# Row scatters of a window-attention and expert kernel: all 50 of a pass behind attention, with their positions computed ahead of the convolution's additions

## The diff under test

`LATE` is the number of a pass's scatters that are issued in the pass's own conv and norm stages; the other `NG - LATE` are left for the next attention stage. It goes from 28 to `NG`, which is 50. GpSimd then issues 25, regroups the next images and issues 25 more, and none in attention. The seven operations of `place` move from behind the convolution's eight additions to ahead of them.

```diff
-LATE = 28
+LATE = NG
...
             aim(i)
+            place(i)
             dve.wait_ge(o_done.h, o_done.upto(i, UNITS))
             for n in range(8):
                 dve.wait_ge(conv_mm.h, conv_mm.upto(i, n // 2 + 1))
                 lo = HCH * (n % 2) + 8 * (n // 2)
                 nc.vector.tensor_tensor(xo[:, :, lo:lo + 8], bank(n % 4).rearrange("p (n k) -> p n k", k=8),
                                         xo[:, :, lo:lo + 8], ALU.add).then_inc(conv_done.h, 1)
-            place(i)
```

## What the kernel has to compute

```python
qkv = xw.reshape(b, hw, C) @ qkv_w.T + qkv_b          # windows of 7 x 7
v = ALPHA * v + shortcut
attn = softmax(einsum('bnqd,bnkd->bnqk', q, k) * HD ** (-0.5))
x_spa = einsum('bnqk,bnkd->bnqd', attn, v)
x_spa = 0.25 * (x_spa + c3 + c5 + c7)                 # three depthwise convolutions of v
xo = BETA * x_spa + shortcut2
xo = THETA * (silu(xo @ ffn_in_w.T) @ ffn_out_w.T) + xo
x = layernorm(xo) * ln_g + ln_b
...
t = t + rnn(layernorm(t), W_ih, W_hh, b_ih, b_hh)     # h = tanh(xp_t + h @ W_hh.T) over 512 steps
...
probs = softmax(xt @ Wr + br); top_p, top_idx = top_k(probs, 2)
h = gelu(einsum('end,edh->enh', xe, W1) + b1)
y = einsum('enh,ehd->end', h, W2) + b2
out = (weights[:, :, None] * sel).sum(axis=1)
```

## Baseline

| what | before |
|---|---|
| median time, lowest, highest | 5114.53 us, 5110.45, 5128.03 |
| the profiled execution: its own time, its span | 5129.76 us, 5128.0 us |
| granted clock of TensorE, mean | 0.895 |
| busy: PE, PEld, DVE, ACT, POOL | 77%, 50%, 54%, 44%, 47% |
| chain that ended last, by engine | PE 53%, another core or an unknown queue 12%, DVE 12%, issue 11%, ACT 6% |
| scatters (L761, POOL) | 857, mean 985 ns, 844.0 us busy |
| DMA of instructions, q8 and q14 | 480 packets, 6.02 MB |

### Its profile

How to read it: one execution, slowest core, us unless ns; L and a number is a source line. 1 busy time by engine, 2 the same in 40 slices (tenths; PEclk the granted TensorE clock), 3 DMA queues, 4 the chain that set the end, 5 groups by cost and what they waited for, 6 DMA issues and landing times.

```text
span 5128.0 us, 94193 instructions
## 1 busy us (share of the span) xinstructions
PE 3971.2 (77%) x30788; PEld 2582.8 (50%) x30788; DVE 2765.8 (54%) x7397; ACT 2274.1 (44%) x4310; POOL 2406.5 (47%) x2873
## 2 busy tenths in 40 slices
PE   5887788877878778788787788852878778787786
PEld 3564554645546456465564554621444444444443
DVE  4563554645546456355463554632666666666665
ACT  2344343443434434444344343430555555555554
POOL 3344533444435444353344532443566656665656
PEclk9899998988989889899898998975989889988888
DMA  4011110211102112011021110201222222222211
GB/s 91 21 44 29 36 33 25 51 31 33 34 26 51 30 32 49 26 38 32 27 49 30 36 32 26 50 16 35 58 60 60 58 60 61 61 60 58 59 50 28
DMA packets 491094, 216.05 MB, mean 42 GB/s; under 512 B 364367, under 2 KB 452420, under 8 KB 490614
## 3 DMA queue, kind: packets, MB, share of 16 engines
q1 hardware_dynamic: 434518, 156.84, 12.9%
q0 software_dynamic: 56096, 53.18, 3.2%
HBM read 91.50 MB, written 90.00 MB: 35 GB/s over the span
## 4 chain that ended last, share of the span: by engine, by line
PE 53%; another core or an unknown queue 12%; DVE 12%; issue 11%; ACT 6%; SPq 2%; POOL 1%; DMA 1%; ACTq 1%; POOLq 1%; DVEq 0%
PE banks L2000 9%; PE banks L2011 6%; PE banks L1639 4%; PE banks L1670 3%; DVE mx L1161 3%; PE banks L1916 2%; PE banks L1652 2%; DVE probs L1165 2%; PE banks L1757 2%; PE banks L1733 2%; PE banks L1758 2%; PE banks L1747 2%; PE banks L1990 2%; PE banks L1701 2%
## 5 line engine op out<-in xcount | busy, mean ns | idle before, releaser
L823 POOL DMA_INDIRECT out_y<-orow,ids x896 | 931.6, 1040 | 647.4 <-issue 621.8
L761 POOL DMA_INDIRECT rows_scratch<-rows,pos_u x857 | 844.0, 985 | 732.1 <-issue 637.5
L2000 PE MATMUL banks<-xs,wst 128*128 128x512 f32 x1792 | 558.4, 462 | 290.9 <-ACT xs L1050 169.4
L729 POOL TENSOR_SCALAR k_heads<-k_sb,const 128x392 f32<-128x392 f32 x516 | 298.7, 591 | 837.7 <-issue 768.3
L1057 ACT ACTIVATE g<-banks,bst 128x512 f32<-128x512 f32 x896 | 585.6, 687 | 203.8 <-PE banks L2000 84.5
L867 ACT ACTIVATE probs<-probs 128x392 f32<-128x392 f32 x512 | 272.8, 536 | 828.4 <-DVE probs L1165 802.2
L2000 PEld LDWEIGHTS banks<-xs,wst 128*128 128x128 f32 x1792 | 375.7, 221 | 390.2 <-ACT xs L1050 213.3
L1639 PE MATMUL banks<-k_heads,q_diag 128*128 128x196 f32 x2048 | 474.1, 353 | 18.4 <-issue 16.3
L740 POOL TENSOR_SCALAR v_heads<-v_tok,const 128x256 f32<-128x256 f32 x516 | 254.5, 514 | 483.3 <-DVE v_tok L1154 479.8
L2011 PE MATMUL banks<-g,w2st 128*64 128x512 f32 x1792 | 449.4, 623 | 0.0
L1551 DVE TENSOR_TENSOR weighed<-banks,rl 128x512 f32<-128x512 f32 x224 | 154.3, 689 | 494.8 <-remote 349.7
(11 more groups left out here) (247 smaller groups left out, 7129.1 us busy)
## 6 DMA issues: line engine op xcount, KB each, us to landing
v_all<-v_tok SPq DMA_DIRECT2D x1032, 32.0 KB
rl<-rows_scratch SPq DMA_DIRECT2D x224, 136.0 KB
w2st<-in_W2pair SPq DMA_DIRECT2D x224, 128.0 KB
x_in<-in_x SPq DMA_DIRECT2D x272, 98.0 KB
rows_scratch<-pad SPq DMA_DIRECT2D x16, 1632.0 KB, 6.8
out_y<-orow,ids POOLq DMA_INDIRECT x896
rows_scratch<-rows,pos_u POOLq DMA_INDIRECT x857
rows_scratch<-pad SPq DMA_DIRECT2D x1, 4352.0 KB, 16.2
```

The costliest lines, as they stand in the source:

```text
L729: last = nc.gpsimd.tensor_scalar(k_heads[:, c % 2, :, h, :], k_sb[:, 0], headmask[:, h:h + 1], 1.0, ALU.mult, ALU.mult)
L761: nc.gpsimd.indirect_dma_start(rows_dram, bass.IndirectOffsetOnAxis(ap=pos_u[held, col:col + 1], axis=0), rows[held, col, :], None, bounds ...
L823: nc.gpsimd.indirect_dma_start(out_rows, bass.IndirectOffsetOnAxis(ap=ids[:, k % 4, r:r + 1], axis=0), orow[:, k % 4, r, :], None, bounds_ ...
L2000: last = mm(bank(j), wst[:, k % 2, side, part, 128 * m:128 * m + 128], xs[:, k % 2, :], start=(part == 0), stop=(part == 1))
```

## Expected

The prediction took TensorE to bound the pass where the change acts. Its terms, -135 + 192 + 24 - 17 = +64 us, were rounded down to +45 us, giving 5160 us, range 5020 to 5290 us.

## On the chip

New time over old: 1.0824, so slower.

The changed kernel takes 5551.07 us, the median of ten runs (5537.57 to 5560.21), against 5127.47 us for the kernel before beside it. The ratio is 1.0824, with a 95% interval of 1.0807 to 1.0841: 8% slower. The profiled execution spans 5533.2 us, against 5128.0 us.

The account below looks back on a forecast made before the run.

Parts of the forecast that it names:

- the positions ahead of the additions: Convolution: seven short VectorE operations between a finished bank and its addition make TensorE wait, 1.5 us a pass, +24 us.
- 12 us a pass for 22 more scatters in the norms: Norms: 22 scatters moved in from attention lengthen two bursts from 14 to 25, 16 times, +192 us.
- attention's gain: Attention: without 22 scatters, five or six chunks get about 1.8 us back each, some 9 us a pass, -135 us.
- the end of the first phase: First phase's end: row transposes and routing chain no longer wait behind late scatters, about 17 us go.
- GpSimd has the room: Conv and norms: GpSimd's own 69 us fit there, where it idles 45 us before the change.
- The rival of the prediction: Norms hide added scatters at 5 us a pass, attention gives 9 back: 5070 or 5000 us; chance of faster 0.31.

## Looking back

### Why the prediction was wrong

The change moved 22 scatters of a pass, which GpSimd had issued in fours among its attention work, into the same pass's convolution and norms, where all 50 now follow in two closed bursts of 25, and it computed their positions ahead of the convolution's additions instead of behind. The prediction was 5160 us with a range of 5020 to 5290 us; the kernel took 5551.07 us, against 5127.47 us before: slower, as forecast, but by 424 us, not by 45. That the direction came out is in part luck. It rested on the norms, priced at +192 us, and they grew by 91 us; the step that made the kernel slow was priced at +24 us. (The sum of its terms was +64 us, taken as +45 without a reason; either is far off.)

**The main cause.** A closed burst of scatters (one each 1.28 us, 0.30 us between them, no wait) nearly stops TensorE within some 10 us and leaves VectorE and ScalarE idle for waits that the profile can't name, and the change put the first burst beside the convolution. That stage went from 9.0 to 43.1 us a pass, +546 us over 16 passes; TensorE fell by degrees to one matmul in 1.4 us, with 376.2 us of unexplained issue gaps against 0.3 before. The same kernel with the scatters held until the additions were done had a convolution of 11.1 us, and as both bursts then fell on the norms, 5359.49 us in all. With a wait of GpSimd for each scatter's descriptors, both bursts opened and nothing else changed, it had one of 12.1 us, norms of 87.5 us and 4915.77 us in all, against 5124.25 us for the kernel before beside it (one run each). In the 32 us behind that convolution, beside 18 scatters with waits, TensorE was busy for 28.22 us; beside two closed bursts of 25 in the norms of another variant it was busy for 15.59 and 11.97 of 32.00 us.

**Missed: the positions ahead of the additions "cost 1.5 us a pass".** This was costed as seven operations on VectorE's path only. That part is about right: with the scatters held back it measured 2.1 us a pass and 30.8 us in all (predicted 24). The step left out what these operations release. The first scatter began 5.3 us behind the first matmul of the convolution instead of 11.4 us, when the stage was over. With this part alone, and 28 scatters as before, the kernel took 5240.15 us against 5038.08 us for the kernel before beside it, with a convolution of 27.6 us.

**Missed: 12 us a pass for 22 more scatters in the norms.** It was worked out from the idle share beside the scatters, 0.40, less that behind them, 0.18, which makes 6 us for 28 us of scatters, and doubled for longer bursts. With all 50 scatters behind attention and the positions where they were, the norms took 26.7 us more, 1.21 us a scatter, and the kernel 5328.66 us against 5038.08 us beside it. The 1.21 us is taken against a trace from another chip or time, at which the kernel before was 89 us slower, so it may be up to 1.5 us (an estimate). The cost of a scatter in a long burst is about its whole step, in the norms and in the convolution alike (16.5 us for 14, which is 1.18 us each; 32.0 us for 25, 1.28 us each). The likely reason was in the trace before: TensorE was busy 24.03 us of 40.00 beside the first 28, and that average held the first microseconds of two short bursts, when the engines still run. A longer burst adds the slow part: with bursts of 25, TensorE was busy for 6.20 of the 22 us that began 10 us behind the first scatter. The prediction said that stops may grow with the bursts, but took too little for it. In the changed kernel itself the norms grew by only 5.7 us a pass, as one burst of the two had moved into the convolution.

**Too small, in the other direction: attention's gain.** Predicted 9 us a pass, -135 us; measured 14.0 us (111.4 to 97.4), -210 us. The sign and the mechanism held: VectorE's waits of no known releaser ahead of the reciprocal L1172 fell from 112.5 to 4.6 us. What was too small is the price of a chunk: one was compared, at 1.8 us, and the six with scatters became 2.4 us shorter each on the mean, from 0.5 to 3.9 us (from the first score matmul of a chunk to that of the next, passes 1 to 15).

**Right: the end of the first phase.** Predicted -17 us; the stretch from the last value tile of the phase to the first operation on the positions fell from 55.4 to 42.1 us, -13 us, since no late scatters stood ahead of the row transposes. **Right too: GpSimd has the room.** It still idled 52 to 55 us ahead of the next pass's heads, although its regrouping had to wait 12.3 us for the slow convolution.

**The rival of the prediction** was that the norms hide the added scatters, at 5 us a pass, and the time falls to 5070 or 5000 us. The 26.7 us refute it. A time below 5000 us came only when both bursts were opened.

**What slows the issue is not settled.** The bytes are not it: scatters of 16 rows instead of 128, with the rest of the rows left unwritten, left the convolution at 43.0 us, with 0.11 MB beside it instead of 0.87. They had as many packets, so a cost that goes by packets stays possible. GpSimd's activity is not it: with copies of 1 us in the place of the scatters the convolution took 11.1 us, and in the 20 us behind it, beside copies alone, TensorE was busy for 19.11 us. Nor was TensorE seen waiting for code. The DMA queues in the window of the convolution after, from 1821 to 1858 us, were these (packets, MB, share):

```profile
q0 software_dynamic: 800, 0.87, 7.4%
q8 instruction: 1, 0.02, 0.2%
```

One block of instructions came in these 37 us, of 0.02 MB. The Trainium skill, "Runtime: NRT & Kernel Launch", section "Instruction fetch mechanics", says that each engine streams its instructions in blocks of 16 KiB through a DMA queue of its own; the trace agrees in size on one code queue (255 packets, 4.18 MB on q8, 16.4 KB each; the 224 of q14 have 8.2 KB each). By the rows above a busy code queue doesn't explain the 1.4 us for a matmul. Nor do the transfers pile up. The rate of the DMA engines in the same 37 us, in 40 slices of 0.93 us:

```profile
GB/s 0 0 38 53 12 28 38 38 0 38 38 33 5 38 38 0 38 38 38 0 38 38 21 17 38 38 0 38 38 38 0 38 38 16 21 38 0 0 0 0
```

The bytes flow evenly beside the whole burst and have all moved by 1854.3 us, 2.2 us behind the start of the last scatter, while TensorE stays slow until 1856.82 us. The effect begins about 3 us behind the first scatter, is full some 10 us behind it and ends 3.7 us behind the end of the last, as if something filled and had to drain. That is a reading, not shown, and by this row it would not be the transfers themselves. The Trainium skill, "DMA: Bandwidth & Descriptors", section "SWDGE vs HWDGE vs iDMA", says that GpSimd writes the descriptors of its DMAs by software into rings in the on-chip memory, which the DMA engines drain. No run here shows how full such a ring was. Whether the wait between scatters helps as a wait, or by lengthening the step from 1.28 to 1.75 us, stays open too.

### What to carry to other kernels

When an operation is moved ahead on one engine, cost what it releases, and beside which stage that then falls, and not only its own microseconds. Treat a run of 14 or more indirect DMAs without a wait between them as a stop of about its own length for the other engines, in either stage that was measured here, and look for it as "issue" and "remote" idle time that begins a few microseconds behind the first and ends behind the last. In groups of four the same scatters cost less (14.0 us a pass for 22 in attention, 0.64 us each). A wait for each one's descriptors, which costs GpSimd 0.47 us each where GpSimd has the time, was worth 635 us here against the changed kernel (5551.07 to 4915.77 us, the second a single run at another time), and is worth trying before any placing.

### What the runs showed of the hardware

- Late in a closed burst of 25 indirect DMAs TensorE did one 64x64 matmul with its weight load in 1.4 us, against 128 in 3.78 us ahead of it. It did 65 in the first 3.09 us of the burst, 25 in the next 6.90 us and 21 in the 21.70 us behind these, while the DMA engines were busy for 8% of the time.
- The size of a scatter hardly matters for it: with 16 rows instead of 128 it lasts 847 instead of 972 ns, 25 of them move 0.11 instead of 0.87 MB in the same 800 packets, and the convolution beside them takes 43.0 instead of 43.1 us.
- The cost falls off sharply when the step grows: at 1.28 us the convolution took 43.1 us, at 1.75 to 1.78 us 12.0 to 12.1 us (four scatters beside it), at 2.26 us 12.5 us, and with no scatters beside it 11.1 us. Behind the convolution TensorE was busy 28.22 of 32.00 us at a step of 1.75 us, against 15.59 and 11.97 beside closed bursts.
- The data of the closed burst don't lag: they flow at the same rate throughout and have moved 2.2 us behind the start of the last scatter.
- The kernel before took 5038.08 us (median of seven) on one chip, 5055.61 and 5124.25 us (one run each) on two others and 5127.47 us beside the changed kernel, so each whole time here is compared with the one beside it.
